# Attention's opening in a new order: x turned by halves of tokens, v turned in other banks, first scores ahead of k's second half

### What is the reference?

```python
q = (x @ Wq).reshape(b, n, HEADS, DIM_HEAD).transpose(0, 2, 1, 3)
k = (x @ Wk).reshape(b, n, KV_HEADS, DIM_HEAD).transpose(0, 2, 1, 3)
v = (x @ Wv).reshape(b, n, KV_HEADS, DIM_HEAD).transpose(0, 2, 1, 3)
...
q = apply_rotary(q, cos, sin)   # t * cos + rotate_half(t) * sin
k = apply_rotary(k, cos, sin)
...
scores = jnp.einsum('bhid,bhjd->bhij', q, k) * scale
scores = jnp.where(causal, scores, jnp.finfo(scores.dtype).min)
attn = jax.nn.softmax(scores, axis=-1)
out = jnp.einsum('bhij,bhjd->bhid', attn, v)
out = out * head_scale
return out.transpose(0, 2, 1, 3).reshape(b, n, HEADS * DIM_HEAD) @ Wo
```

### What does the change do?

The plan's opening is written anew. x of the first sequence comes in two transfers and is turned by halves of tokens, into turned and mix, each chunk split as it comes. The cosine and sine tables come by halves too. The order of the first projections is k's first half, q's second half, q's first half, k's second half, v. Of q's second half the rotary part is done by GpSimd (take, swap, times_cos, times_sin, rope_add, rope_lo at half width), the other three pieces stay on VectorE, and those of k's second half come behind the first two scores. v is turned in turned, right after it is taken and ahead of the first scores. TensorE gets 22 products whose result nobody reads at its start, and 12 more ahead of the turn of v. x of the second sequence is also turned by halves, in the ring. In the experts' part three kinds of square roots share one semaphore; their work and order are the same. The diff is cut to its core.

```diff
@@ -66,30 +66,34 @@
         plan.extend([("output", H, w) for w in ws])
         plan.extend([("add_output", H, w) for w in ws])
-    def turn_x(b, c):
-        plan.extend([("turn_x", b, c), ("xT_hi", b, c), ("xT_lo", b, c)])
+    def turn_x(b, half):
+        plan.append(("turn_x", b, half))
+        for which in ([(b, half, 0), (b, half, 1)] if b == 0 else [(b, half)]):
+            plan.extend([("xT_hi", *which), ("xT_lo", *which)])
     weights("k", 0)
     weights("q", 0)
-    plan.append(("load_tables",))
+    plan.extend([("load_x", 0, 1), ("load_tables", 0), ("load_rest", 1)])
     weights("v", 0)
     weights("q", 1)
+    def piece(who, half):
+        plan.extend([(kind, who, half) for kind in ("near", "far", "join", "part_hi")])
     turn_x(0, 0)
     turn_x(0, 1)
-    def pieces(half):
-        for who in ("k", "q"):
-            plan.extend([(kind, who, half) for kind in ("near", "far", "join", "part_hi")])
-        plan.extend([("part_lo", who, half) for who in ("k", "q")])
-    plan.extend([("first", "k", 0), ("first", "q", 0), ("project", "v", 0), ("first", "k", 1), ("first", "q", 1)])
-    pieces(0)
-    plan.append(("take", "v", 0))
+    plan.extend([("first", "k", 0), ("first", "q", 1), ("take", "q", 0), ("swap", "q", 0)])
+    piece("k", 0)
+    plan.extend([("first", "q", 0), ("first", "k", 1), ("project", "v", 0)])
+    piece("q", 0)
+    plan.extend([("part_lo", "k", 0), ("part_lo", "q", 0)])
+    plan.extend([("times_cos", "q", 0), ("times_sin", "q", 0), ("rope_add", "q", 0)])
+    plan.extend([("take", "v", 0), ("rope_hi", "q", 0), ("rope_lo", "q", 0)])
+    plan.extend([("turn_v", 0), ("v_copy", 0), ("v_hi", 0)])
     for i in range(2):
         plan.extend([("scores", 0, i), ("max", 0, i), ("exp", 0, i)])
-    pieces(1)
-    plan.append(("turn_v", 0))
+    piece("k", 1)
+    plan.extend([("part_lo", "k", 1), ("v_lo", 0)])
     rope("q", 1)
-    plan.extend([("v_copy", 0), ("v_hi", 0), ("v_lo", 0)])
     weights("q", 2)
     out_weights(0)
     settle()
...
@@ -248,6 +252,8 @@
...
     for item in plan:
+        if item[:2] == ("turn_x", 0) or item in (("first", "k", 1), ("turn_v", 0)):
+            continue
...
@@ -322,20 +328,47 @@
...
         done = {kind: sem(f"{kind}_done") for kind in kinds}
-        row_consts_loaded, dve_step, normal_done = sem("row_consts_loaded"), sem("dve_step"), sem("normalised")
+        row_consts_loaded, dve_step = sem("row_consts_loaded"), sem("dve_step")
...
             sem("ident_loaded"), sem("hidden_loaded"), sem("consts_ready"), sem("unit_ready"), sem("head_scale_loaded"))
-        x_loaded = [sem(f"x{b}_loaded") for b in range(B)]
+        x_first, x_second, x_later = sem("x_first_loaded"), sem("x_second_loaded"), sem("x_later_loaded")
+        x_loaded = [(x_first, x_second), (x_later, x_later)]
...
+        def rope_cols(who, n):
+            return slice(BANK if (who, n) == ("q", 0) else 0, N)
+        def rope_part(who, n):
+            return cos_part[:, (ropes.index((who, n)) + 1) % 2, rope_cols(who, n)]
...
             return ring[:, lo:lo + width]
+        def x_turned(b, half, c):
+            return ring_cols(("turn_x", b, half), c * BANK, BANK) if b else (turned, mix)[half][:, c, :]
+        def xT_count(kind, b, half):
+            return count(kind, b, half) if b else count(kind, b, half, KT - 1)
+        def first_at(who, half):
+            return mix[:, 0, :] if (who, half) == ("k", 1) else ring_cols(("first", who, half), 0, BANK)
+        def turned_v(G, start, width):
+            if G:
+                return ring_cols(("turn_v", G), start, width)
+            return turned[:, :, :].rearrange("p a n -> p (a n)")[:, start:start + width]
...
@@ -387,14 +420,18 @@
...
             sp.dma_start(ident[:, :], ident_d).then_inc(ident_loaded, 16)
-            sp.dma_start(y_sb[:, 0:TILES, :], x_rows[0]).then_inc(x_loaded[0], 16)
+            sp.dma_start(y_sb[:, 0:TILES // 2, :], x_rows[0][:, 0:TILES // 2, :]).then_inc(x_loaded[0][0], 16)
             for kind, *which in plan:
-                if kind == "load_tables":
-                    sp.dma_start(cos_sb[:, :], cos_d).then_inc(done[kind], 16)
-                    sp.dma_start(sin_sb[:, :], sin_d).then_inc(done[kind], 16)
+                if kind in ("load_tables", "load_rest"):
+                    (half,) = which
+                    cols = slice(half * BANK, (half + 1) * BANK)
+                    sp.dma_start(cos_sb[:, cols], cos_d[:, cols]).then_inc(done[kind], 16)
+                    sp.dma_start(sin_sb[:, cols], sin_d[:, cols]).then_inc(done[kind], 16)
                 if kind == "load_x":
-                    (b,) = which
-                    sp.dma_start(y_sb[:, b * TILES:(b + 1) * TILES, :], x_rows[b]).then_inc(x_loaded[b], 16)
+                    b, half = which
+                    first = half * TILES // 2
+                    sp.dma_start(y_sb[:, b * TILES + first:b * TILES + first + TILES // 2, :], x_rows[b][:, first:first + TILES // 2, :]
+                                 ).then_inc(x_loaded[b][half], 16)
...
@@ -412,10 +449,11 @@
...
                         sp.wait_ge(done["rope_add"], count(kind, *which) - 1)
-                    else:
-                        sp.wait_ge(done["join"], 4)
-                    sp.dma_start(rotated[0:64, :], taken[64:128, :]).then_inc(done[kind], 16)
-                    sp.dma_start(rotated[64:128, :], taken[0:64, :]).then_inc(done[kind], 16)
+                    if count(kind, *which) == 2:
+                        sp.wait_ge(done["join"], 3)
+                    cols = rope_cols(*which)
+                    sp.dma_start(rotated[0:64, cols], taken[64:128, cols]).then_inc(done[kind], 16)
+                    sp.dma_start(rotated[64:128, cols], taken[0:64, cols]).then_inc(done[kind], 16)
...
@@ -436,13 +474,23 @@
...
+            def idle_products(n):
+                for _ in range(n):
+                    nc.tensor.transpose(mix[:, 1, 0:P], ident[:, :], ident[:, :])
+            idle_products(22)
...
                     if kind == "turn_x":
-                        pe.wait_ge(done["xT_lo"], count("xT_lo", *which))
+                        pe.wait_ge(done["xT_lo"], xT_count("xT_lo", *which))
                     if kind == "first":
-                        pe.wait_ge(done["far"], count("far", *which))
+                        if which == ["q", 1]:
+                            pe.wait_ge(done["take"], count("take", "q", 0))
+                        else:
+                            pe.wait_ge(done["far"], count("far", *which))
...
@@ -478,22 +526,29 @@
...
-                    b, c = which
-                    pe.wait_ge(x_loaded[b], 16)
-                    free_ring(item)
-                    for t in range(TILES):
-                        last = nc.tensor.transpose(ring_cols(item, t * P, P), y_sb[:, b * TILES + t, c * P:(c + 1) * P], ident[:, :])
+                    b, half = which
+                    pe.wait_ge(x_loaded[b][half], 32 if b else 16)
+                    if b:
+                        free_ring(item)
+                    for c in range(KT):
+                        for t in range(TILES // 2):
+                            last = nc.tensor.transpose(x_turned(b, half, c)[:, t * P:(t + 1) * P],
+                                                       y_sb[:, b * TILES + half * TILES // 2 + t, c * P:(c + 1) * P], ident[:, :])
...
                     pe.wait_ge(done["weights_lo"], count("weights_lo", who, 0))
-                    pe.wait_ge(done["xT_lo"], count("xT_lo", 0, KT - 1))
-                    free_ring(item)
+                    if item == ("first", "k", 1):
+                        pe.wait_ge(done["xT_lo"], count("xT_lo", 0, 1, 0))
+                    else:
+                        free_ring(item)
...
                     for k, (c, a, m) in enumerate(passes):
-                        last = nc.tensor.matmul(ring_cols(item, 0, BANK), w[:, a, c, :], xT[0][:, m, c, half * BANK:(half + 1) * BANK],
+                        if (a, m) == PARTS[0]:
+                            pe.wait_ge(done["xT_lo"], count("xT_lo", 0, half, c))
+                        last = nc.tensor.matmul(first_at(who, half), w[:, a, c, :], xT[0][:, m, c, half * BANK:(half + 1) * BANK],
...
@@ -514,16 +569,22 @@
...
                     (G,) = which
+                    if G == 0:
+                        idle_products(12)
                     pe.wait_ge(done["take"], count("take", "v", G))
-                    free_ring(item)
+                    if G:
+                        free_ring(item)
                     for t in range(TILES):
-                        last = nc.tensor.transpose(ring_cols(item, t * P, P), v_sb[:, G % 2, t * P:(t + 1) * P], ident[:, :])
+                        last = nc.tensor.transpose(turned_v(G, t * P, P), v_sb[:, G % 2, t * P:(t + 1) * P], ident[:, :])
...
                     G = H // SHARE
-                    if H == 0:
-                        pe.wait_ge(done["part_lo"], count("part_lo", "q", i // 4))
```

(100 more changed lines are left out.)

20 lines of the change are left out of this document (9 added, 11 removed).

### Where does the old version spend its time?

One profiled execution on the slowest core, in us unless ns is written; L12 is line 12 of the kernel. 1 busy time (PEld: TensorE's weight loads), 2 busy tenths in 40 slices (PEclk: granted clock), 3 DMA queues, 4 the chain that ended last, 5 costly groups with the idle time before them and its releaser, 6 DMA issues. The chain is left out here.

```text
span 1187.7 us, 23557 instructions
## 1 busy us (share of the span) xinstructions
PE 1135.0 (96%) x8096; PEld 1043.9 (88%) x8096; DVE 805.2 (68%) x1899; ACT 790.4 (67%) x1653; POOL 709.8 (60%) x485
## 2 busy tenths in 40 slices
PE   5899999999999999999999999999989999999997
PEld 4799999999998998899999999998779889898886
DVE  4575676665667657666766766677587665777767
ACT  2576766676675667668777666765477895676555
POOL 2677667766774765678785577550165864466431
PEclk9899999999999999999999999999999999999999
DMA  3231121111211111221111211110110100100002
GB/s 102 70 127 46 32 59 45 33 28 50 51 35 33 45 33 28 49 54 33 32 46 32 59 46 36 28 28 1 41 33 19 41 19 15 37 24 24 10 10 72
DMA packets 48789, 47.57 MB, mean 40 GB/s; under 512 B 13080, under 2 KB 43288, under 8 KB 48416
## 3 DMA queue, kind: packets, MB, share of 16 engines
q1 hardware_dynamic: 48384, 45.99, 15.0%
q10 hardware_dynamic: 288, 0.07, 0.0%
HBM read 24.03 MB, written 2.10 MB: 22 GB/s over the span
## 5 line engine op out<-in xcount | busy, mean ns | idle before, releaser
L536 PE MATMUL ring<-kT,qT 128*128 128x384 f32 (+5 forms) x1152 | 244.1, 347 | 3.1 <-ACT exps L701 2.6
L701 ACT ACTIVATE exps<-ring,neg_max 128x128 f32<-128x128 f32 (+7 forms) x256 | 189.4, 743 | 55.8 <-DVE neg_max L845 54.8
L845 DVE CUSTOM_DVE_ANT_0 ring<-ring,hidden 128x128 f32<-128x128 f32 (+7 forms) x256 | 191.6, 769 | 21.6 <-PE ring L536 20.6
L718 ACT ACTIVATE exp_parts<-turned 128x512 fp32r<-128x512 f32 x192 | 114.6, 597 | 133.6 <-PE turned L551 113.4
L536 PEld LDWEIGHTS ring<-kT,qT 128*128 128x128 f32 x1152 | 185.8, 189 | 14.4 <-issue 3.8
L572 PE MATMUL mix<-exp_parts,v_parts 128*128 128x256 f32 x1152 | 184.2, 295 | 0.4 <-DVE exp_parts L863 0.4
L551 PE MATMUL turned<-ident,exps 128*128 128x128 f32 x1152 | 178.5, 273 | 4.5 <-DVE exp_parts L863 3.7
L551 PEld LDWEIGHTS turned<-ident,exps 128*128 128x128 f32 x1152 | 141.3, 141 | 22.8 <-issue 3.6
L863 DVE TENSOR_TENSOR exp_parts<-turned,exp_parts 128x512 fp32r<-128x512 f32 x192 | 131.9, 687 | 29.6 <-ACT exp_parts L718 29.4
L572 PEld LDWEIGHTS mix<-exp_parts,v_parts 128*128 128x128 f32 x1152 | 149.2, 190 | 0.6 <-DVE exp_parts L863 0.6
L973 POOL TENSOR_TENSOR cos_part<-taken,cos_sb 128x1024 f32<-128x1024 f32 x38 | 91.3, 2403 | 94.6 <-ACT taken L669 94.6
(11 more groups left out here) (225 smaller groups left out, 2178.6 us busy)
## 6 DMA issues: line engine op xcount, KB each, us to landing
rotated<-taken SPq DMA_DIRECT2D x76, 256.0 KB, 3.7
raw_q<-in_L_attn_Wq_dram SPq DMA_DIRECT2D x32, 128.0 KB, 3.6
raw_o<-in_L_attn_Wo_dram SPq DMA_DIRECT2D x32, 128.0 KB, 3.3
ffn_mu_next<-in_L_ffn_mu_dram SPq DMA_DIRECT2D x28, 128.0 KB, 2.6
y_sb<-in_L_attn_x_dram SPq DMA_DIRECT2D x2, 1024.0 KB, 7.2
exps_and_mu<-in_L_ffn_mu_dram SPq DMA_DIRECT2D x1, 2048.0 KB, 9.1
ffn_w_sb<-in_L_ffn_W_dram SPq DMA_DIRECT2D x8, 256.0 KB
ffn_w_sb<-in_L_ffn_W_dram SPq DMA_DIRECT2D x14, 128.0 KB, 2.6
```

The source lines that it names most:

```text
L536: last = nc.tensor.matmul(ring_cols(item, half * BANK, piece), qT[:, H % QUERIES, a, i * P:(i + 1) * P], kT[:, G % 2, m, half * piece:(hal ...
L701: nc.scalar.activation(dst, tile, ACT.Exp, bias=neg_max[:, H % 2, i:i + 1], scale=-1.0, accum_out=row_sum[:, H % 2, i:i + 1]).then_inc(don ...
L718: nc.scalar.activation(exp_parts[:, slot % HELD, 0, :], turned[:, n % 2, :], ACT.Copy).then_inc(done[kind], 1)
L845: nc.vector.tensor_tensor_reduce(tile, tile, later, -1.0, 3.0e38, ALU.add, ALU.min, neg_max[:, H % 2, i:i + 1]).then_inc(done[kind], 1)
```

### How long did it take before?

| what | before |
|---|---|
| median of 3 runs | 1190.53 us (1190.1 to 1190.68) |
| the profiled execution's own time | 1189.53 us |
| its span in the profile | 1187.7 us |
| TensorE (PE) busy | 1135.0 us, 96% |
| VectorE (DVE) busy | 805.2 us, 68% |
| ScalarE (ACT) busy | 790.4 us, 67% |
| GpSimd (POOL) busy | 709.8 us, 60% |
| mean granted clock of TensorE | 0.991 |

### What was expected?

It took TensorE to bound the whole kernel and a chain through waits the opening; 4.9, 2.6 and 5.5 us less, with 2 us given back, made 11 us: 1190.5 becomes 1179.5 us, between 1175 and 1185.5.

### Did it help?

The kernel now needs 1.0% less time.

| | before | after |
|---|---|---|
| median | 1190.32 us (1189.91 to 1190.68, 4 runs) | 1176.84 us (1175.38 to 1179.08, 4 runs) |
| ratio | 1 | 0.9897, 95% interval 0.9884 to 0.991 |
| the profiled execution's own time | 1189.53 us | 1175.38 us |
| its span | 1187.7 us | 1173.4 us |
| TensorE busy | 1135.0 us | 1132.2 us |

The account below looks back on a forecast made before the run.

Parts of the forecast that it names:

- TensorE is full from 60 us on, so the opening's gain is kept: Whole kernel: TensorE busy 490.86 of 500 us, so time the opening hands on earlier comes off the end nearly one for one.
- the way to a slower kernel: Between heads: shifted score banks and new waits cost about 0.45 us on 32 heads, 14 us, giving 1193.5 us; slower 0.04.
- The first products would start near 10 instead of 14.85 us: Opening: first products wait for only half of x and start near 10 instead of 14.85 us, 4.9 us less.
- Those products would run at the later pace, 2.6 us less: Opening: the first twelve products, 5.46 us before, run at the later pace of 2.88 us, 2.6 us less.
- v's turn without the wait, 5.5 us less: Opening: turning v no longer waits for VectorE's second-half pieces, another 5.5 us less; v turned near 20 us.
- GpSimd's half-width steps would fit ahead of v's low parts: Opening, GpSimd: four added half-width steps of about 1.2 us should fit before v's low parts start near 23 us.
- 2 us had been set aside for what is given back: After v's low parts start: 2 us of the gain given back, in waits for GpSimd and in the ramp.
- The start of v's low parts: Opening, GpSimd: v's low parts start near 23 us instead of 36.28 us, 13 us earlier.

### Why was the prediction right, and where its terms were off?

1. **The main cause.** The kernel took 12.3 us less by the ratio (0.9897, 95% interval 0.9884 to 0.991; 1176.84 against 1190.32 us), where 11 us and 1179.5 us had been forecast, within 1175 to 1185.5. The cause is that the chain of waits which ends in GpSimd's rotary work for head 1 is walked 10.8 us sooner. Its links: the first products start 4.1 us earlier, the first twelve take about 2.3 us less, and v's turn, with head 1's projection behind it, no longer waits 5.46 us for VectorE's pieces of the second halves, which is worth 4.5 us on this chain (from the end of the first projections to v's turn it is 1.8 instead of 6.3 us). So v is turned at 21.23 instead of 32.11 us, GpSimd starts v's low parts at 24.55 instead of 36.28 us and ends head 1's rotary work at 38.51 instead of 49.36 us; ScalarE, and through it TensorE, waits for that end, and the second sequence's first turn of x comes 10.8 us earlier, at 54.69 instead of 65.52 us. Undone one at a time in the new kernel, the parts cost at that turn of x: v's turn put back behind the pieces 4.1 us (the kernel takes 1182.59 us), all of q's rotary part given back to VectorE 2.3 us (1179.27 us), x waited for whole (and k's weights asked for behind it) 1.4 us, no 22 idle products at the start 0.8 us, the first scores behind k's second half 0.3 us. That leaves about 2 of the 10.8 us which no kernel took apart; the turning and splitting of x by halves, and k's second half in other banks, were not undone alone.

2. **TensorE is full from 60 us on, so the opening's gain is kept.** Right. Between 200 and 700 us TensorE is busy 490.91 against 490.86 us. The waits between heads did not grow; the way to a slower kernel, 0.45 us on each of 32 heads from the shifted rotation of banks, did not happen.

3. **The first products would start near 10 instead of 14.85 us.** They start at 10.74 us, 4.1 us earlier instead of 4.9. Of this 1.1 us is the earlier first turn of x (7.67 instead of 8.79 us); the other 3.0 us lie between that turn and the first product (3.1 instead of 6.1 us), since only half of x has to be turned and split first, and is turned faster. With both halves asked for first and waited for, the products start at 12.42 us and the second sequence's turn is 1.4 us later.

4. **Those products would run at the later pace, 2.6 us less.** They do: 18 take 4.75 us, so twelve some 3.2 us, 2.3 us less than 5.46. But up to 0.9 us of that is the execution that was read: the kernel before with v turned at once, unchanged up to there, ran the same twelve in 4.53 us. And the prediction put the idle products down as what brings the pace, and they are not: without the 22 at the start the 18 take 4.84 us, with the turns of x, slow though they are, right ahead of them. The 22 are worth 0.8 us, by faster turns; the 12 ahead of v's turn nothing.

5. **v's turn without the wait, 5.5 us less.** The wait was seen rightly, but as a thing of v alone. With v turned at once in the kernel before and nothing else, only 1.2 us came off, and 0.9 us of these are the faster first products: head 1's projection then waited 6.60 us for VectorE to clear the same ring banks, and was as slow behind that wait (4.54 us) as before (4.81 us), where the new kernel takes 2.91 us. In the new kernel, where k's second half goes to mix and q's is taken out of the ring at once, v's early turn is worth 4.1 us. The sum came out right since both were in the change; the reason given was half of it.

6. **GpSimd's half-width steps would fit ahead of v's low parts.** They do, at 1.28 to 1.74 us each where 1.2 had been estimated: the last ends 1.5 us before v's low parts start. All of q on VectorE costs 2.3 us at the second sequence's turn, since GpSimd then waits 1.32 us for VectorE's last piece and 1.63 us for head 1's q, which ScalarE takes later. Both engines pay for working side by side: VectorE's joins take 1.19 to 1.89 us instead of 0.69, and GpSimd's splits of 0.61 us take 1.06 us, twice. These two are the 0.9 us by which GpSimd's run (13.96 us from v's low parts to the end of head 1's rotary part) is longer than before (13.08 us). 2 us had been set aside for what is given back; it was 0.9 us, and v's turn itself, at 1.09 instead of 1.94 us, made up for it. The start of v's low parts came 11.7 us earlier where 13 had been forecast, so two terms were off in opposite ways, and that they nearly cancel, 11 forecast and 10.8 found, is luck.

7. **What the opening does not explain.** 10.8 us lie in the opening, and run again beside other kernels the ratio was 0.9907, 11.1 us. In the pair of profiled executions another 3.5 us arise later: two stalls of TensorE, equally long in both (about 2.5 us), were followed by a fall of the clock in the execution before (0.91 over 20 us) and not in the one after. The kernel after with v turned late has falls at both stalls too (0.96 and 0.95 in the two stretches of 20 us from 340 us, 0.91 in the one from 480 us), and the kernel before with the 22 idle products has one, its other stall being short. From the second sequence's first turn of x to the end the profiled executions took 1122.2 us before and 1118.7 us after, but also 1117.8 us before with the 22 idle products and 1121.6 us after with v turned late. So this part does not follow the opening. Whether the change makes the falls rarer stays open.

### What carries over to other kernels?

When a transpose or projection waits for a bank, list everything that waits for the same reader before pricing it: turning v early gave 1.2 us at most while head 1's projection stayed held by the same reader, and 4.1 us once that was free too. Before a difference is put down to an edit, compare the work ahead of it that the edit leaves alone: here the same twelve products took 5.46 us in one trace and 4.53 us in another. Read the gain of an opening at a landmark where the bound engine has become full, not from whole times, which here scattered by more than most parts were worth. Idle products ahead of real work are worth trying where they fill a wait that is followed by slow products (0.9 us for 8 of them in one trace here). The 12 that filled a wait behind which the work ran at full pace anyway (2.90 us without them, 2.91 with them) were worth nothing.

### What did the runs show of the hardware?

In these traces VectorE and GpSimd hold each other up where VectorE takes both its inputs from SBUF and GpSimd reads SBUF too, by what is left of the operation that came first. In the kernel after GpSimd multiplies from 17.75 to 19.04 us, and VectorE's join, two inputs from SBUF, which begins at 18.40 us, ends 0.55 us behind it; with q all on VectorE, and GpSimd idle, the same join takes 0.69 us. The kernel after, then that one:

```profile
17.61 0.68 DVE L908 TENSOR_TENSOR rotated<-ring,sin_sb 64x512 f32<-64x512 f32 x1
17.75 1.29 POOL L1057 TENSOR_TENSOR rotated<-rotated,sin_sb 128x512 f32<-128x512 f32 x1 [0.32 <-DMA rotated<-taken]
18.40 1.19 DVE L913 TENSOR_TENSOR cos_part<-cos_part,rotated 128x512 f32<-128x512 f32 x1
```

```profile
18.35 0.69 DVE L905 TENSOR_TENSOR cos_part<-cos_part,rotated 128x512 f32<-128x512 f32 x1
```

The product out of PSUM just ahead (ring times sin_sb, 0.68 us) overlaps GpSimd's and is not slowed. The Trainium skill, SBUF — State Buffer, section Who interferes with whom, states this rule: a VectorE operation with two SBUF inputs contends with a GpSimd operation that reads SBUF, whoever comes second waits until the first has finished, and one with at most one SBUF input (outside VectorE's two-port modes) does not. The traces agree with it, in numbers 1.19 and 1.89 us against 0.69, and 0.68 us unchanged. The longest of these joins, beside v's low parts on GpSimd (24.55 to 26.95 us):

```profile
25.61 1.89 DVE L913 TENSOR_TENSOR cos_part<-cos_part,rotated 128x512 f32<-128x512 f32 x1
```

TensorE's eight turns of x took 1.94 us without idle products ahead and 1.04 us with them, nearly twice, as between its levels of 1.2 and 2.4 GHz. The granted clock of that stretch reads 1.00 in both, so this is inferred from the durations. The products after either ran alike (4.84 and 4.75 us for 18). In the kernel before, with the 22 idle products and a wait of 1.09 us behind them, the sixteen turns were as slow as without (3.57 against 3.65 us). Stalls of the same length (about 17.4 us busy of 20) were followed by a lower clock in some executions (0.91 granted) and not in others (1.00).
